# Latent attention on eight cores: keys as differences of quarters, and another order for the first two pairs of heads

**Trace summary.** The page is one execution under the profiler, slowest core; times in us unless marked ns, Lnnn a source line. Parts: engine busy times, 40 slices in busy tenths (PEclk is TensorE's granted clock), DMA queues, the critical chain, the costliest instruction groups (busy, mean ns, idle before and its releaser), DMA issues. The chain is left out here.

```text
span 527.8 us, 8167 instructions; the slowest of 8 cores (521.3 to 527.8 us)
## 1 busy us (share of the span) xinstructions
PE 480.1 (91%) x2722; PEld 243.8 (46%) x2722; DVE 407.6 (77%) x866; ACT 322.4 (61%) x572; POOL 245.1 (46%) x167
## 2 busy tenths in 40 slices
PE   1857799999999999999999999999789979999894
PEld 1443445444444444444544444453445554454553
DVE  4375888988988998998998966656866778985566
ACT  1546677777877867867767766743442157778310
POOL 2544286686786786786786785572020000000000
PEclk9966799999999999999999999999789999999999
DMA  8211021111011111101100000000220000000000
GB/s 211 62 42 80 1 83 28 40 47 59 40 44 48 41 42 40 42 35 24 41 20 23 2 0 2 2 0 1 75 86 0 0 1 1 1 1 1 1 1 20
DMA packets 8267, 17.01 MB, mean 32 GB/s; under 512 B 2065, under 2 KB 4497, under 8 KB 8098
## 3 DMA queue, kind: packets, MB, share of 16 engines
q1 hardware_dynamic: 8226, 16.49, 10.0%
HBM read 8.30 MB, written 0.26 MB: 16 GB/s over the span
## 5 line engine op out<-in xcount | busy, mean ns | idle before, releaser
L641 ACT ACTIVATE probs<-ps_s 128x512 f32<-128x512 f32 x256 | 134.0, 613 | 16.8 <-PE ps_s L956 11.9
L967 PE MATMUL ps_o<-probs,v_tm 128*64 128x512 f32 x512 | 124.1, 605 | 0.0
L582 POOL TENSOR_TENSOR prob_sum<-prob_sum,probs 128x512 f32<-128x512 f32 x46 | 79.9, 1737 | 66.2 <-DVE prob_sum L797 63.1
L774 DVE CUSTOM_DVE_ANT_0 above<-ps_p,above 128x512 f32<-128x512 f32 x118 | 79.4, 682 | 34.4 <-PE ps_p L1004 34.3
L627 ACT ACTIVATE above<-ps_p 128x512 f32<-128x512 f32 x118 | 66.9, 597 | 51.6 <-PE ps_p L1000 50.8
L956 PE MATMUL ps_s<-q_hi,k_hi 64*128 64x512 f32 x256 | 77.9, 428 | 0.2 <-ACT above L620 0.2
L956 PE MATMUL ps_s<-q_lo,k_hi 64*128 64x512 f32 x256 | 74.2, 405 | 0.0
L583 POOL TENSOR_TENSOR prob_sum<-prob_sum,probs 128x512 f32<-128x512 f32 x46 | 71.7, 1558 | 0.0
L956 PE MATMUL ps_s<-q_hi,k_lo 64*128 64x512 f32 x256 | 64.7, 396 | 0.0
L956 PEld LDWEIGHTS ps_s<-q_hi,k_hi 64*128 64x128 f32 x256 | 33.3, 186 | 52.0 <-issue 48.4
L1000 PE MATMUL ps_p<-k_hi,q_hi 64*128 64x512 f32 x118 | 49.9, 462 | 7.7 <-DVE shift_tm L774 7.3
(11 more groups left out here) (275 smaller groups left out, 879.3 us busy)
## 6 DMA issues: line engine op xcount, KB each, us to landing
swapped<-rot SPq DMA_DIRECT2D x30, 256.0 KB, 2.4
vx<-in_vx_empty SPq DMA_DIRECT2D x1, 2048.0 KB, 8.6
x_tm<-in_x SPq DMA_DIRECT2D x2, 256.0 KB, 3.9
probs<-in_wq SPq DMA_DIRECT2D x1, 512.0 KB, 6.0
probs<-in_wk SPq DMA_DIRECT2D x1, 512.0 KB, 8.6
cos<-in_cos SPq DMA_DIRECT2D x1, 512.0 KB, 8.8
sin<-in_sin SPq DMA_DIRECT2D x1, 512.0 KB, 11.0
prob_sum<-in_wo SPq DMA_DIRECT2D x2, 256.0 KB, 11.2
```

What stands on the lines that cost most here:

```text
L582: pool.tensor_tensor(prob_sum[c][:, 0], prob_sum[c][:, 0], tile[:, 0], ALU.add)
L641: act.activation(probs[u % 4][:, h], score_bank(u, h), ACT.Exp, scale=DH ** -0.5).then_inc(exp_done[h], 1)
L774: dve.tensor_tensor_reduce(to, bank, to, 1.0, LOWEST, ALU.add, ALU.max, shift_tm[m % 2][:, 2 * k + h:2 * k + h + 1]).then_inc(emptied("hal ...
L967: last = pe.matmul(ps_o[own[h], :], t.v_tm[:, KEY_TILES[k]], probs[u % 4][:, h], start=(k == 0), stop=(k == TT - 1))
```

**Starting point.**

- two timed runs: 529.80 and 529.88 us, median 529.84 us
- the profiled execution's own time: 529.61 us
- its span on the slowest core: 527.8 us
- TensorE products busy: 480.1 us (91%)
- VectorE busy: 407.6 us (77%)
- ScalarE busy: 322.4 us (61%)
- GpSimd busy: 245.1 us (46%)

**Reference program.**

```python
h = layernorm(x)                       # x: 4 x 1024 x 128, f32
c_q, c_kv = h @ w_down_q.T, h @ w_down_kv.T          # 64 wide
q = rope(heads(c_q @ w_up_q.T))        # 16 heads of 64
k = rope(heads(c_kv @ w_up_k.T))
v = heads(c_kv @ w_up_v.T)
attn = softmax(q @ k.T * 64 ** -0.5)   # no mask, 1024 keys
out = (attn @ v) @ w_out.T + x
...                                    # then experts, a causal layer, a low-rank MLP
```

**Modification.** The keys are kept in quarters, each of the first three as its difference from the next, so three of four pairs of key tiles go on from a finished one (before: two of four). The second quarter itself is kept as well, as a fifth block (`k_blocks[:, 0]`), by a copy ahead of the subtraction; the maxima's `diff` then takes blocks 1 and 3, `half` blocks 0 and 4. The subtraction is of 768 columns (before 512). The first pair's swap goes by DMA for queries as for keys, and VectorE does its cosine products in the meantime; the second pair is projected ahead of the maxima into buffers of its own, and both its products, cosine and sine, are GpSimd's. ScalarE casts the up-projection weights after the normalised input is copied. Six products that nothing reads are set ahead of the first maxima.

```diff
     def scalar(act):
-        act.wait_ge(w_in, 16 * 2)
-        for o in range(2):
-            act.copy(t.w_hi[o][:], w_raw[o]).then_inc(w_hi, 1)
         act.wait_ge(wd_in, 16 * 3)
         for c in range(NQC):
             act.wait_ge(n_turned, c + 1)
             act.activation(h_fm[:, c * QC:(c + 1) * QC], turn_bank[c], ACT.Identity, bias=lnp[:, 1:2],
                            scale=lnp[:, 0:1]).then_inc(h_ready, 1)
+        act.wait_ge(w_in, 16 * 2)
+        for o in range(2):
+            act.copy(t.w_hi[o][:], w_raw[o]).then_inc(w_hi, 1)
...
-KEY_TILES = (4, 5, 0, 1, 6, 7, 2, 3)
-FIRST_PAIR_PROJECT_AT, PAIR_PROJECT_AT = {2: 0, 4: 1}, {0: 0, 4: 1}
-FIRST_PROJECT_AT = {1: 0, 3: 1}
-FIRST_TAKE_AT = {2: 0, 4: 1}
+KEY_TILES = (6, 7, 4, 5, 2, 3, 0, 1)
+QUARTER = S // 4
+PAIR_PROJECT_AT = {0: 0, 4: 1}
...
-    return KEY_TILES[k] < CT
+    return k >= TT // 4
...
     def gpsimd(pool):
 
-        pool.wait_ge(t.tables_in, 16 * 2)
-        for c in range(NQC):
-            wait_emptied(pool, "project", 0, 0, c)
-        pool.tensor_tensor(first_cos, rot[0][:], t.cos[:], ALU.mult).then_inc(first_cos_done, 1)
-        pool.wait_ge(rot_done, 2)
+        pool.wait_ge(k_diff_done, 1)
         for o in range(2):
             pool.wait_ge(hi_done, o + 1)
-            pool.tensor_tensor(lo_parts[o][0][:], rot[o][:], hi_parts[o][0][:].bitcast(F32), ALU.subtract).then_inc(lo_done, 1)
-        for o in range(2):
-            pool.wait_ge(swapped_in[o], 32 * (1 + o))
-            pool.tensor_tensor(rot[o][:], rot[o][:], t.cos[:], ALU.mult).then_inc(late_cos_done, 1)
+            pool.tensor_tensor(lo_parts[o][0][:], rot[o][:], hi_parts[o][0][:, :].bitcast(F32), ALU.subtract).then_inc(lo_done, 1)
+        pool.wait_ge(t.tables_in, 16 * 2)
+        for o in (1, 0):
+            pool.wait_ge(swapped_in[o], 32 * 2)
+            for x, by in ((rot_of(1, o), t.cos), (swapped[o][:, :], t.sin)):
+                pool.tensor_tensor(x, x, by[:], ALU.mult).then_inc(second_rope, 1)
...
         for o in range(2):
+            for c in range(NQC):
+                take(1, o, c)
             hi(0, o)
-        for k in range(FIRST_TILES):
-            for i in (2 * k, 2 * k + 1):
-                first_above(i)
-            if k in FIRST_TAKE_AT:
-                for c in range(NQC):
-                    take(1, FIRST_TAKE_AT[k], c)
+        for i in range(2 * FIRST_TILES):
+            first_above(i)
...
         def difference(m):
 
-            dve.wait_ge(rot_done, 2 * (m + 1))
-            k = rot[1]
-            dve.tensor_tensor(k[:, 0:QC], k[:, 0:QC], k[:, QC:], ALU.subtract).then_inc(k_diff_done, 1)
+            dve.wait_ge(rot_done, nth(m, 1))
+            if m >= AHEAD:
+                wait_filled(dve, "half", m - AHEAD, TT - 1, 0)
+            k = rot_of(m, 1)
+            dve.tensor_copy(k_blocks[m % AHEAD][:, 0], k[:, QUARTER:2 * QUARTER]).then_inc(k_kept, 1)
+            dve.wait_ge(k_kept, m + 1)
+            dve.tensor_tensor(k[:, 0:3 * QUARTER], k[:, 0:3 * QUARTER], k[:, QUARTER:], ALU.subtract).then_inc(k_diff_done, 1)
...
-            if b == 0 and n == 0:
-                rope_sin(1, 0)
-                rope_add(1, 0)
...
-            if b == 1 and n == 0:
-                lo(1, 0)
...
-            if b == 0 and n == 0:
-                rope_sin(1, 1)
             if b == 0 and n < LAST:
                 rope_add(n + 1, 1)
+            if b == 1 and n == 0:
+                rope_add(1, 0)
+            if b == 4 and n == 0:
+                lo(1, 0)
...
-        rope_sin(0, 0)
-        rope_add(0, 0)
-        rope_sin(0, 1)
-        rope_cos(0, 1)
-        rope_add(0, 1)
+        dve.wait_ge(t.tables_in, 16 * 2)
+        for o in range(2):
+            first_cosine(o)
+        for o in range(2):
+            rope_sin(0, o)
+            rope_add(0, o)
         difference(0)
...
-            pe.matmul(bank, queries(m, k, h), k_hi[m % AHEAD][own[h], 0:QC], start=True, stop=True).then_inc(full, 1)
+            pe.matmul(bank, queries(m, k, h), k_blocks[m % AHEAD][own[h], 1:4:2], start=True, stop=True).then_inc(full, 1)
...
-            pe.matmul(bank, queries(m, k, h), k_hi[m % AHEAD][own[h], QC:], start=True, stop=True).then_inc(full, 1)
+            pe.matmul(bank, queries(m, k, h), k_blocks[m % AHEAD][own[h], 0::4], start=True, stop=True).then_inc(full, 1)
...
         t.late_tensor(pe)
+        for o in range(2):
+            first_project(1, o)
 
         pe.wait_ge(t.late_copied, 5)
+        keep_warm(pe, ps_s[:, 0], t.w_hi[0][:, 0:P], t.c_hi[0][:, 0:QC], 6)
         for k in range(FIRST_TILES):
             first_maxima(k)
-            if k in FIRST_PROJECT_AT:
-                first_project(1, FIRST_PROJECT_AT[k])
```

More of the change, by code:

```diff
@@ L358, in projects_in @@
 def projects_in(n, b):
-    return (FIRST_PAIR_PROJECT_AT if n == 0 else PAIR_PROJECT_AT).get(b) if n + 2 < PAIRS else None
+    return PAIR_PROJECT_AT.get(b) if n + 2 < PAIRS else None
 def turn_in(n, b):
@@ L419, in latent_attention @@
     own = [slice(h * DH, (h + 1) * DH) for h in range(2)]
-    q_hi, k_hi, q_lo, k_lo = ([sb(f"{n}{p}", [P, S], F32R) for p in range(AHEAD)] for n in ("q_hi", "k_hi", "q_lo", "k_lo"))
+    q_hi, q_lo, k_lo = ([sb(f"{n}{p}", [P, S], F32R) for p in range(AHEAD)] for n in ("q_hi", "q_lo", "k_lo"))
+    k_blocks = [sb(f"k_blocks{p}", [P, 5, QUARTER], F32R) for p in range(AHEAD)]
+    k_hi = [x[:, 1:].rearrange("p b k -> p (b k)") for x in k_blocks]
     hi_parts, lo_parts = (q_hi, k_hi), (q_lo, k_lo)
@@ L428, in latent_attention @@
     rot = [sb(f"rot{o}", [P, S]) for o in range(2)]
+    second_rot = [x[:].rearrange("p k f -> p (k f)") for x in (t.n_tm, t.x_tm)]
     swapped = [sb(f"swapped{o}", [P, S]) for o in range(2)]
@@ L439, in latent_attention @@
     prep = [t.ps_p[:, i] for i in range(BANKS)] + [ps_s[:, SCORE_BANKS - 1]]
-    first_cos = probs[0][:].rearrange("p h q -> p (h q)")
+    first_cos = [probs[o][:].rearrange("p h q -> p (h q)") for o in range(2)]
     late_added = sem("b_late_added")
-    first_cos_done, late_cos_done = sem("b_first_cos"), sem("b_late_cos")
+    second_rope = sem("b_second_rope")
     diff_bank, half_bank = (ps_s[:, 0], ps_s[:, 1], ps_o[:]), (ps_s[:, 2], ps_s[:, 3])
@@ L447, in latent_attention @@
     hi_done, lo_done, k_diff_done = sem("b_hi_done"), sem("b_lo_done"), sem("b_k_diff_done")
-    shift_in = sem("b_shift_in")
+    shift_in, k_kept = sem("b_shift_in"), sem("b_k_kept")
     prep_full, prep_read = ([sem(f"b_{n}{i}") for i in range(BANKS + 1)] for n in ("prep_full", "prep_read"))
@@ L452, in latent_attention @@
     swapped_in = [sem(f"b_swapped_in{o}") for o in range(2)]
-    shuffled = sem("b_shuffled")
     sin_done, cos_done, rot_done = sem("b_sin"), sem("b_cos"), sem("b_rot")
@@ L476, in emptied, with rot_of, nth @@
         return prep_read[uses[use][0]]
+    def rot_of(m, o):
+        return second_rot[o] if m == 1 else rot[o][:, :]
+    def nth(m, o):
+        return 2 * m + (1 - o if m == 1 else o) + 1
     def wait_probs(engine, unit):
@@ L499, in swap @@
                 wait_emptied(sp, "project", m, o, c)
+            if 0 < m < 3:
+                sp.wait_ge(rot_done, nth(m - 1, o))
             for i in range(2):
-                sp.dma_start(swapped[o][i:P:2, :], rot[o][1 - i:P:2, :]).then_inc(swapped_in[o], 16)
+                sp.dma_start(swapped[o][i:P:2, :], rot_of(m, o)[1 - i:P:2, :]).then_inc(swapped_in[o], 16)
         def place_shift(m, c):
@@ L513, in sync @@
         later = list(t.w)
+        swap(0, 0)
         swap(0, 1)
+        swap(1, 1)
         swap(1, 0)
         place_shift(0, 0)
-        swap(1, 1)
         for n in range(PAIRS):
@@ L589, in take @@
         def take(m, o, c):
-            if m > 0:
-                act.wait_ge(lo_done, 2 * m - 1 + o)
+            if m > 1:
+                act.wait_ge(lo_done, 1 + o if m == 2 else 2 * m - 1 + o)
             bank = wait_filled(act, "project", m, o, c)
-            act.copy(rot[o][:, c * QC:(c + 1) * QC], bank).then_inc(emptied("project", m, o, c), 1)
+            act.copy(rot_of(m, o)[:, c * QC:(c + 1) * QC], bank).then_inc(emptied("project", m, o, c), 1)
         def hi(m, o):
@@ L600, in hi @@
             else:
-                act.wait_ge(rot_done, 2 * m + 1)
+                act.wait_ge(rot_done, nth(m, 0))
             if m >= AHEAD:
                 wait_scores(act, UNITS * (m - AHEAD + 1))
-            act.copy(hi_parts[o][m % AHEAD][:], rot[o][:]).then_inc(hi_done, 1)
+            act.copy(hi_parts[o][m % AHEAD][:, :], rot_of(m, o)).then_inc(hi_done, 1)
         def wait_above_free(i):
@@ L654, in prepare @@
                 copy_o(2 * n)
-            if n == 0 and b == 1:
-                hi(1, 0)
             if b == 2 and n + 1 < PAIRS:
                 hi(n + 1, 1)
+            if n == 0 and b == 2:
+                hi(1, 0)
             if b == 6 and n + 2 < PAIRS:
@@ L699, in rope_sin, with first_cosine @@
         def rope_sin(m, o):
[L700 to L707, removed]
```

(27 more changed lines are left out.)

**Predicted.** TensorE was taken to set the time from about 60 us on, the first pair's preparation through VectorE before that. 529.8 less 5 (steady) and 7 (start) gave about 517.8; predicted 517.5 us, range 512 to 523.5.

**After the run.** Run time stayed within half a per cent, up by 0.32%.

The changed kernel is not faster. The ratio of its times to those of the kernel before is 1.0032, with a 95% interval from 1.002 to 1.0045: 1.7 us more on 529.8 us. Forecast was 517.5 us. (Some executions of every kernel run several per cent longer, the cores of one die at a lower clock; ratios leave these out, and where a single execution is left, its time is given without a ratio.) All ratios here are to the kernel before, timed beside the other.

A forecast was written before the change was run, and what follows sets the result against it.

The forecast's parts named there:

- 32 pairs of shift products fewer, 7 us: Steady part, third of a chunk's four blocks: sixteen chunks each lose two pairs of shift products at 0.22 us, saving 7 us.
- VectorE's 0.6 us more come back as 0.3 us per pair, 2 us in all: Steady part: longer difference and copy add 0.6 us; 0.84 us idle, less 0.45 for TensorE's shorter block, leaves 0.3 wait.
- the start brings 7 us: Start of the kernel: earlier latents, shorter first maxima and less TensorE waiting together save 7 us, partly eaten by other work.
- the casts and the maxima: Start: weights' casts no longer ahead of the latents, 2 us; second pair's projections out of the first maxima, 1.5 to 2.
- TensorE's wait of 4.11 us in the first blocks: First blocks: VectorE loses two sine products and the sum that waited for GpSimd; 3.5 of the 4.11 us come back.
- GpSimd's products as a possible cost: Start: GpSimd's longer work, with the warming products, eats some of the 7 us; no size given.
- The way to the other side: VectorE becomes the limit, TensorE waits in every block, swaps land late: 5 us steady and 3 start lost, about 526 us.

**Why the prediction was wrong.**

**The cause.** The change takes products from TensorE in a stretch of each pair where VectorE has no gap, and gives VectorE more to do there. Each block has two maxima on VectorE. Between the second block's two, VectorE has a pair sum and the subtraction that makes the next pair's keys; the change adds a copy (0.28 us) and subtracts 768 columns (0.96 us) in place of 512 (0.68 us). So the second maximum ends 3.21 us after the first, before 2.62, and a product of TensorE in the third block, which now also stands earlier in its order, waits for it. The third block therefore grew from 4.37 to 4.75 us where its products alone need 3.98, as the seventh block shows, which has the same products and no subtraction beside it. With the copy left out and the old subtraction, but TensorE's work as changed, the third block took 4.14 us and the kernel 0.9944 of the time before (0.9913 to 0.9974). With the keys in halves again and the new start kept, it took 0.9926 (0.9882 to 0.9971).

**The step "32 pairs of shift products fewer, 7 us".** The count and the 0.22 us were right: 64 products went, and the seventh block fell from 4.38 to 3.98 us. But that is the only block that shows it, 0.4 us per pair. The other half of the saving fell into the third block, where TensorE waits for VectorE, and was worth nothing.

**The step "VectorE's 0.6 us more come back as 0.3 us per pair, 2 us in all".** This is the step that failed. The extra work was sized well (0.56 us). But the 0.84 us of VectorE's idle time that were set against it stood in front of the fourth block's first maximum, three maxima behind the one that TensorE waits for. In front of the awaited one VectorE had no idle time: pair sum, subtraction and maximum follow each other. The wait in the third block is 4.75 - 3.98 = 0.77 us per pair, not 0.3. The order in the stretch does not help: with the subtraction behind both maxima the third block fell to 3.99 us and the fourth rose from 4.25 to 4.99, because its products wait for the third block's maxima, and VectorE's whole stretch up to there, from the end of the second block's first maximum to the end of the third's first, stayed 6.50 us long (before the change 5.93, after it 6.52).

**What was not in the sum.** The first, fourth and fifth blocks of a pair grew by 0.18, 0.07 and 0.12 us. The first and fifth wait for a maximum that stands behind the subtraction for a low part, and that became longer: the median of the queries' from 1.65 to 1.85 us, of the keys' from 2.05 to 2.16. It did so with VectorE's old work and TensorE's new order too, not with the keys in halves; so it comes with TensorE's changed products, and by what way was not tried. In sum a pair: -0.4 in the seventh block, +0.38 in the third, +0.37 in these three, so 0.35 us more, where 0.6 us less was forecast.

On four of the eight cores one later pair took another 1.0 us, so that five pairs took 203.0 to 203.1 us on them and 202.1 to 202.2 on the others. On the second core:

```profile
224.69 2.55 POOL L593 TENSOR_TENSOR prob_sum<-prob_sum,early_sum 128x512 f32<-128x512 f32 x1
224.89 1.20 DVE L736 TENSOR_TENSOR k_lo<-rot,k_blocks 128x1024 fp32r<-128x1024 f32 x1
...
237.75 1.08 PE L988 MATMUL ps_p<-prob_sum,ones 128*64 128x512 f32 x4 [1.21 <-POOL prob_sum L593]
```

Here VectorE's subtraction is the quick one (1.20 us) and GpSimd's addition the long one (2.55); on the slowest core in the same pair they take 2.16 and 1.28. GpSimd's later additions come late by it, and 12.9 us on TensorE waits 1.21 us for the last of them. On all four cores such a wait stands behind such a quick subtraction, and the kernels before and with the keys in halves have neither. (One more quick subtraction, near the end of the attention, went without a wait.) What turns the order of the two was not tried.

**The step "the start brings 7 us".** It brought 3.5 us up to the first transposition of shifts, mean of the cores (4.65 on the slowest), the casts and the maxima together: forecast were 3.5 to 4, so that part held. How much of it the six warming products gave was not tried; during the first maxima the granted clock was 0.65 (31.8 to 40.0 us), before 0.51 (34.5 to 45.1). The other 3.5 us were to come from TensorE's wait of 4.11 us in the first blocks. That wait went and another took its place: the second pair's sum for the queries, now behind the second block, holds ScalarE's cast, the cast holds the Relus, and TensorE waits 2.18 us and then runs a stretch at half speed. On the slowest core, from the first transposition of shifts to the second:

| kernel | us | TensorE busy | idle | granted clock |
|---|---|---|---|---|
| before | 24.08 | 18.12 | 5.96 | 0.78 |
| after | 23.74 | 20.18 | 3.56 | 0.76 |
| with that sum one block earlier | 20.45 | 18.52 | 1.93 | 0.83 |

So 2.4 us of idle time were indeed saved, and 2.1 us went again because TensorE was busy longer, with fewer products but more of them at the lower clock: at a granted clock of 0.50 to 0.53 it was busy for 6.4 us before (48.0 to 58.5) and for 11.2 after (7.6 in 40.0 to 48.0, 3.6 in 58.0 to 61.6). The forecast priced the wait and not the clock. With the sum one block earlier neither the wait nor the half speed behind it is there, on any core. The prediction named GpSimd's products as a possible cost; they ended at 44.72 us, in time. It did not ask what stands behind the cast on ScalarE.

**A further 1.3 us** went in the second pair's first half, in every kernel with the new start, also with the keys in halves (21.2 us; 21.15 in the changed kernel; 19.84 before; 20.6 to 21.2 in the others). There the product that sums the weights waits for GpSimd, 1.2 us on all cores; before it did not wait. The timeline after, with VectorE's pair sum, GpSimd's addition and the copy:

```profile
93.55 1.43 DVE L800 TENSOR_TENSOR prob_sum<-probs 128x1024 f32<-128x1024 f32 x1
93.86 2.24 POOL L593 TENSOR_TENSOR prob_sum<-prob_sum,probs 128x512 f32<-128x512 f32 x1
94.90 1.35 DVE L745 CAST k_blocks<-rot 128x256 fp32r<-128x256 f32 x1
...
96.24 1.08 PE L988 MATMUL ps_p<-prob_sum,ones 128*64 128x512 f32 x4 [1.24 <-POOL prob_sum L593]
```

GpSimd's addition takes 1.28 us alone. Begun 0.31 us after the pair sum it takes 2.24 and ends at 96.10, 1.12 us after the pair sum's end at 94.98. Why GpSimd stands later there with the new start was not tried.

**The way to the other side** that the prediction named, VectorE as the limit with 5 us lost in the steady part and 3 in the start, was near in its mechanism and too small in its price. TensorE does wait for maxima, though in some blocks of a pair and not in every one. Five pairs took 2 to 3 us more instead of 3 us less, and hardly any of the first pair's 3.5 us came. Its 526 us were 5 us short. (The forecast's own sum gave 517.8 us where it says 517.5; nothing hangs on the 0.3.)

**What stays open.** In the traces the attention ends 0.3 us earlier than before (mean of the cores), yet the times say 1.7 us more. The rest lies in the unchanged part behind it, 147.4 us against 146.7 in the mean. There the time goes with the granted clock: over both kernels' cores, those with a clock of 1.00 in the first 22 us of that part took 145.2 to 145.5 us for it, those with 0.92 or 0.93 took 146.8 to 147.7, with 0.84 148.4 and 148.7, with 0.74 150.8. The slowest core of the kernel after is the one with 0.74, before it is one with 0.84: 2.1 us between them. Why a core gets which clock there was not tried. The mean of that part came out between 146.9 and 148.1 us in five of the six other kernels, in no order with the end of the attention (in the sixth 151.8, two of its cores having a clock of 0.93 over the whole execution). The 1.7 us are clear of noise over all timed executions, so the change may reach that part too, by its clock for one; no run set this apart.

**What to carry to other kernels.**

Before pricing work taken from one engine, find for that block which result of another engine its products wait for, and how long that engine has been busy without a gap up to it: if the stretch is full, products saved beside it are worth nothing and work added in it costs about one for one. Idle time counts for a chain only if it stands ahead of the awaited result. When a wait only moves to the next block as the order is changed, it is the stretch's work that must shrink; and when a wait is taken away, look at what queues behind the instruction that takes its place, and at the clock at which the work runs that is left.

**What was not expected of the hardware.**

A copy of 128x256 from SBUF to SBUF takes VectorE 0.28 to 0.30 us seven times in eight on every core of the changed kernel, and 1.35 us the once that it was issued inside a GpSimd addition: from 94.90 to 96.25, while the addition ended at 96.10. With the keys in halves, the subtraction of 512 columns that stands there instead took 1.75 us, elsewhere 0.68. And the addition itself had stood behind VectorE's pair sum. So the two engines here take turns by whole instructions, and don't share. By the Trainium skill, page "SBUF — State Buffer", section "Who interferes with whom", VectorE and GpSimd have a port pair in common which one instruction holds to its end, and a VectorE copy in its two-port mode or an operation with two SBUF inputs contends for it. The trace agrees in both directions: the copy ended 0.15 us after the addition, and the addition 1.12 us after the pair sum, close to its 1.28 us alone. That the copy ran in that mode is not shown by itself. The order matters for the whole kernel: of the subtraction for a low part and GpSimd's addition beside it, the pair took 1.20 and 2.55 us on one core and 2.16 and 1.28 on another, and where TensorE waited later, it was the first way.

The half-speed stretch behind the wait of 2.18 us was the other surprise: the eight weighing products took 3.54 us instead of 1.94, so the wait cost 1.6 us more than its own length. The granted clock was 1.00 from 48 to 57 us, 0.53 from 58.0 to 61.6 and 1.00 again from 61.6 to 70; with the wait gone it did not fall there on any core. In the 7 us from 40 on, the granted clock was 0.50, the lower of its two levels (1.2 of 2.4 GHz), although TensorE was busy for 6.56 of them, and the warming products had run just ahead of the maxima.
